# Attention scores: 64-row keys of two heads on two alternating double PSUM slots, with unread matmuls ahead of three blocks

### What does this kernel compute?

```python
# attention, on xn = layernorm(x);  B, S, E = 4, 1024, 256;  16 heads, D = 64
Q = einsum('bse,ned->nbsd', xn, WQ)
K = einsum('bse,ned->nbsd', xn, WK)
scores = einsum('nbsd,nbSd->nbsS', K, Q) / sqrt(d)
scores = triu(scores)
scores = where(scores == 0, finfo(float32).min, scores)
attn = softmax(scores, axis=-1)
inp_down = einsum('bse,ned->nbsd', xn, WV_down)
v_down = einsum('nbss,nbsd->nbsd', attn, inp_down)      # the diagonal of attn alone
s = xn + mean_n(einsum('nbsd,nde->nbse', v_down, WV_up))
# experts: top 10 of 64 x 64 product keys for each of 8 heads, gelu, weighted sum
g = silu(experts(xn))
out = x + s * g
```

### Which lines change?

The keys are no longer padded: `kT` holds both heads in 128 rows, and each head's score matmul reads 64 of them; the matmuls of the two heads alternate, and both heads of a key group become ready together. The key groups come in the order 0, 4, 1, 5, 2, 6, 7, 3. A step takes one of two double slots, PSUM tensors (0, 1) or (2, 3), in turns; a wide group (i < 4) fills two tensors, a narrow one packs both heads into one, and the projections go into the tensor that a narrow step leaves free. A block's matmuls may start when the step before last has been masked. ScalarE takes the signs of both heads of a narrow group in one instruction, and VectorE tests them in one; only group 7 is tested straight from PSUM. The keys are copied by VectorE alone. Ahead of groups 0, 6 and 3, TensorE makes four 512-wide matmuls a turn (one, two and one) whose results nothing reads.

```diff
--- before.py
+++ after.py
@@ -67,24 +67,41 @@
 INPUT_AT, FIRST_VALUES_AT = 8, 12
 BLOCKS = 2 * SB
 
-QUERY_AT, QUERY_TAKEN_AT, KEY_AT, KEY_TAKEN_AT = (3, 4), 3, (7, 8), 8
-SIGNED = [n for n in range(BLOCKS) if n not in (0, 15)]
+ORDER = (0, 4, 1, 5, 2, 6, 7, 3)
+STEPS = (0, 1, 2, 3, 4, 5, 5, 6)
+FREED_AT = (-2, 0, 2, 4, 6, 8, 8, 10)
+WIDE = SB // 2
+UNSIGNED = 7
+QUERY_AT, KEY_AT, QUERY_TAKEN_AT, KEY_TAKEN_AT = 1, 3, 3, 7
+WARM_AT = (0, 5, 7)
 SCORE_CREDIT = 5
 MASK_SLOTS = 4
 
 
-def score_slot(n):
-
-    if n < SB:
-        return (0, 1, 3)[n % 3], 0
-    return (3, 0, 1)[(n - SB) // 2 % 3], n % 2 * 512
-
-
-def slot_before(n):
-
-    if n < SB:
-        return n - 3 if n >= 3 else (-5, -3, -1)[n]
-    return n - 6 if n >= SB + 6 else SB - 3 + (n - SB) // 2
+def pairs_of(odd, step):
+
+    return (0, 1) if (odd + step) % 2 == 0 else (2, 3)
+
+
+def score_slot(v, h, odd):
+
+    mine = pairs_of(odd, STEPS[v])
+    if ORDER[v] < WIDE:
+        return mine[h], 0
+    return mine[ORDER[v] == SB - 1], h * 512
+
+
+def projected(odd):
+
+    return pairs_of(odd, STEPS[QUERY_AT])[1]
+
+
+def signs_before(v, h=0):
+
+    return sum(2 if i < WIDE else 1 for i in ORDER[:v] if i != UNSIGNED) + h
+
+
+SIGNS = signs_before(SB)
 
 
 def build(nc, x, wq, wk, wvd, wvu, fq, fb, k1, k2, w_up, w_down, out):
@@ -125,7 +142,7 @@
         wqk = sb("wqk", [P, 2, NC, P], where=first)
         qT = sb("qT", [P, 2, S], where=first)
 
-        kz = gates[:, :, :].rearrange("p f t -> p (f t)")[:, 0:4 * S].rearrange("p (o h s) -> p o h s", o=2, h=2)
+        kT = gates[:, :, :].rearrange("p f t -> p (f t)")[:, 0:2 * S].rearrange("p (o s) -> p o s", o=2)
         on_diag = sb("on_diag", [P, MASK_SLOTS, P], where=first)
         sign = sb("sign", [P, MASK_SLOTS, S], BF16, where=first)
         masked = sb("masked", [P, MASK_SLOTS, S], where=first)
@@ -198,8 +215,7 @@
         wdT_ready = sem("wdT_ready")
         proj_ready = sem("proj_ready")
         q_taken = sem("q_taken")
-        k_taken = [sem(f"k_taken{h}") for h in range(2)]
-        keys_zeroed = sem("keys_zeroed")
+        k_taken = sem("k_taken")
         signs_ready = sem("signs_ready")
         scores_ready = sem("scores_ready")
         masked_ready = sem("masked_ready")
@@ -369,46 +385,46 @@
 
             def take_queries(it, odd):
                 act.wait_ge(proj_ready, it * 2 + 1)
-                nc.scalar.mul(qT[:, odd, :], pair[2][:, :], -float(D) ** -0.5).then_inc(q_taken, 1)
-
-            def take_keys(it, odd):
-                act.wait_ge(proj_ready, it * 2 + 2)
-                act.wait_ge(keys_zeroed, 1)
-                nc.scalar.copy(kz[D:P, odd, 1, :], pair[2][D:P, :]).then_inc(k_taken[1], 1)
+                nc.scalar.mul(qT[:, odd, :], pair[projected(1 - odd)][:, :], -float(D) ** -0.5).then_inc(q_taken, 1)
 
             def attend(p, last):
                 for b in range(B):
                     it, odd = p * B + b, b % 2
 
                     def signs(n):
-                        if n not in SIGNED:
+                        v, h = n // 2, n % 2
+                        i = ORDER[v]
+                        w = S - i * P
+                        if i == UNSIGNED or (i >= WIDE and h):
                             return
-                        w = S - n // 2 * P
-                        act.wait_ge(scores_ready, it * BLOCKS + n + 1)
-
-                        act.wait_ge(masked_ready, it * BLOCKS + n - 3 + SCORE_CREDIT)
-                        k, c = score_slot(n)
-                        nc.scalar.activation(sign[:, n % MASK_SLOTS, 0:w], pair[k][:, c:c + w], ACT.Sign).then_inc(signs_ready, 1)
-
+                        act.wait_ge(scores_ready, it * SB + v + 1)
+
+                        act.wait_ge(masked_ready, it * BLOCKS + n - 3 + (i >= WIDE) + SCORE_CREDIT)
+                        k, c = score_slot(v, h, odd)
+                        if i < WIDE:
+                            nc.scalar.activation(sign[:, n % MASK_SLOTS, 0:w], pair[k][:, c:c + w], ACT.Sign
+                                                 ).then_inc(signs_ready, 1)
+                        else:
+                            nc.scalar.activation(sign[:, n % MASK_SLOTS:n % MASK_SLOTS + 2, 0:w],
+                                                 pair[k][:, :].rearrange("p (h c) -> p h c", h=2)[:, :, 0:w], ACT.Sign
+                                                 ).then_inc(signs_ready, 1)
 
                     act.wait_ge(stats_kept[odd], (p * (B // 2) + b // 2) * 3)
                     signs(0)
                     for n in range(BLOCKS):
-                        i, h = n // 2, n % 2
+                        i, h = ORDER[n // 2], n % 2
                         w = S - i * P
-                        signs(n + 1)
+                        if n + 1 < BLOCKS:
+                            signs(n + 1)
                         act.wait_ge(masked_ready, it * BLOCKS + n + 1 + SCORE_CREDIT)
                         nc.scalar.activation(masked[:, n % MASK_SLOTS, 0:w], masked[:, n % MASK_SLOTS, 0:w], ACT.Exp,
                                              bias=low_now[:, odd, i, h:h + 1], scale=-1.0,
                                              accum_out=sum_now[:, odd, i, h:h + 1]).then_inc(exp_done, 1)
                         if n == QUERY_TAKEN_AT and not (last and b == B - 1):
                             take_queries(it + 1, 1 - odd)
-                        if n == KEY_TAKEN_AT and not (last and b == B - 1):
-                            take_keys(it + 1, 1 - odd)
 
             act.sem_inc(exp_done, MASK_SLOTS)
             take_queries(0, 0)
-            take_keys(0, 0)
             with act.Fori(0, PAIRS - 1) as p:
                 attend(p, False)
             attend(PAIRS - 1, True)
@@ -549,7 +565,7 @@
             dve.wait_ge(xnT_ready, NT // 4)
             def take_keys(it, odd):
                 dve.wait_ge(proj_ready, it * 2 + 2)
-                nc.vector.tensor_copy(kz[0:D, odd, 0, :], pair[2][0:D, :]).then_inc(k_taken[0], 1)
+                nc.vector.tensor_copy(kT[:, odd, :], pair[projected(1 - odd)][:, :]).then_inc(k_taken, 1)
 
             def keep_diagonal(n, odd):
 
@@ -557,7 +573,7 @@
                 nc.vector.tensor_tensor_reduce(
                     out=on_diag[:, n % MASK_SLOTS, :], in0=masked[:, n % MASK_SLOTS, 0:P], in1=ident[:, :],
                     scale=1.0, scalar=0.0, op0=ALU.mult, op1=ALU.add,
-                    accum_out=diag_now[:, odd, n // 2, n % 2:n % 2 + 1]).then_inc(diag_done, 1)
+                    accum_out=diag_now[:, odd, ORDER[n // 2], n % 2:n % 2 + 1]).then_inc(diag_done, 1)
 
             def attend(p, last):
                 for b in range(B):
@@ -565,26 +581,38 @@
 
                     dve.wait_ge(stats_kept[odd], (p * (B // 2) + b // 2) * 3)
                     for n in range(BLOCKS):
-                        i, h = n // 2, n % 2
+                        v, h = n // 2, n % 2
+                        i = ORDER[v]
                         w = S - i * P
                         at = it * BLOCKS + n
 
-                        dve.wait_ge(exp_done, at + 1)
-                        k, c = score_slot(n)
-                        zeros = sign[:, n % MASK_SLOTS, 0:w]
-                        if n in SIGNED:
-                            dve.wait_ge(signs_ready, it * len(SIGNED) + SIGNED.index(n) + 1)
-                            nc.vector.tensor_scalar(zeros, zeros, 0.0, BIG, ALU.is_equal, ALU.mult)
+                        k, c = score_slot(v, h, odd)
+                        slot = n % MASK_SLOTS
+                        if b == 0 and n in (0, 1, 2):
+                            dve.wait_ge(exp_done, at + (1, 1, 2)[n])
+                        if i < WIDE:
+                            dve.wait_ge(signs_ready, it * SIGNS + signs_before(v, h) + 1)
+                            nc.vector.tensor_scalar(sign[:, slot, 0:w], sign[:, slot, 0:w], 0.0, BIG, ALU.is_equal, ALU.mult)
+                        elif h == 0 and i != UNSIGNED:
+                            dve.wait_ge(signs_ready, it * SIGNS + signs_before(v) + 1)
+                            nc.vector.tensor_scalar(sign[:, slot:slot + 2, 0:w], sign[:, slot:slot + 2, 0:w], 0.0, BIG,
+                                                    ALU.is_equal, ALU.mult)
+                        elif h == 0:
+                            dve.wait_ge(scores_ready, it * SB + v + 1)
+                            nc.vector.tensor_scalar(sign[:, slot:slot + 2, 0:w],
+                                                    pair[k][:, :].rearrange("p (h c) -> p h c", h=2)[:, :, 0:w], 0.0, BIG,
+                                                    ALU.is_equal, ALU.mult)
+                        if n >= MASK_SLOTS or b > 0:
+                            dve.wait_ge(exp_done, at + 1)
+                            if n >= MASK_SLOTS:
+                                keep_diagonal(n - MASK_SLOTS, odd)
+                            else:
+                                keep_diagonal(n - MASK_SLOTS + BLOCKS, 1 - odd)
```

(65 more changed lines are left out.)

### What did one profiled run look like?

How to read it: one execution, slowest core, us unless ns; L and a number is a source line. 1 busy time by engine, 2 the same in 40 slices (tenths; PEclk the granted TensorE clock), 3 DMA queues, 4 the chain that set the end, 5 groups by cost and what they waited for, 6 DMA issues and landing times.

```text
span 2958.7 us, 54135 instructions
## 1 busy us (share of the span) xinstructions
PE 2439.5 (82%) x16608; PEld 1700.5 (57%) x16608; DVE 2492.0 (84%) x10934; ACT 1385.2 (47%) x2359; POOL 246.0 (8%) x254
## 2 busy tenths in 40 slices
PE   5989889899989338888888888888888888888879
PEld 3444444344444237666676776666667767666667
DVE  4777778778777799999899999998999999989982
ACT  3878778788788322332423423324234133232331
POOL 0000000000000011010110110101101101011010
PEclk9999999999999759889898998898989988989979
DMA  5000000000010000000000000000000000000000
GB/s 153 5 1 4 1 5 4 1 4 4 1 61 1 4 1 1 9 8 2 9 1 9 9 2 9 8 2 9 1 9 9 2 9 8 2 9 2 7 8 4
DMA packets 36414, 29.65 MB, mean 10 GB/s; under 512 B 22256, under 2 KB 35568, under 8 KB 35824
## 3 DMA queue, kind: packets, MB, share of 16 engines
q1 hardware_dynamic: 36080, 25.73, 2.8%
HBM read 21.53 MB, written 4.19 MB: 9 GB/s over the span
## 4 chain that ended last, share of the span: by engine, by line
PE 43%; DVE 40%; issue 8%; ACT 4%; DVEq 3%; DMA 1%; SPq 0%; ACTq 0%; POOL 0%; POOLq 0%
PE pair L891 11%; PE pair L970 8%; PE pair L872 8%; PE pair L982 7%; DVE hot_p L751 6%; DVE hot_w L755 5%; DVE sc L643 3%; DVE best_at L647 3%; DVE chunks L804 3%; PE pair L1016 3%; DVE best_at L641 2%; DVE hot_f L749 2%; DVE best L645 2%; PE pair L957 2%; DVEq L585 2%
## 5 line engine op out<-in xcount | busy, mean ns | idle before, releaser
L891 PE MATMUL pair<-qT,gates 128*128 128x512 f32 (+3 forms) x1536 | 612.7, 526 | 103.6 <-DVE low_now L586 102.0
L982 PE MATMUL pair<-wup_sb,chunks 128*128 128x256 f32 x2048 | 511.4, 394 | 130.7 <-DVE chunks L804 95.6
L458 ACT ACTIVATE chunks<-pair 128x512 f32<-128x512 f32 x256 | 153.1, 598 | 965.8 <-PE pair L970 965.6
L982 PEld LDWEIGHTS pair<-wup_sb,chunks 128*128 128x128 f32 x2048 | 389.0, 195 | 242.6 <-DVE chunks L804 131.3
L970 PE MATMUL pair<-xnT,wdT 128*128 (+1 forms) x2048 | 489.0, 382 | 0.0
L891 PEld LDWEIGHTS pair<-qT,gates 128*128 128x128 f32 x1536 | 252.4, 196 | 357.0 <-issue 191.5
L586 DVE CUSTOM_DVE_ANT_0 masked<-pair,sign 128x512 f32<-128x512 f32 (+7 forms) x512 | 388.3, 758 | 67.4 <-issue 0.5
L401 ACT ACTIVATE masked<-masked,low_now 128x512 f32<-128x512 f32 (+7 forms) x512 | 396.0, 773 | 82.5 <-DVE low_now L586 69.8
L970 PEld LDWEIGHTS pair<-xnT,wdT 128*128 128x128 f32 x2048 | 386.7, 191 | 66.3 <-issue 17.7
L444 ACT ACTIVATE gates<-pair 128x512 f32<-128x512 f32 x256 | 270.8, 1058 | 267.6 <-PE pair L957 267.3
L957 PE MATMUL pair<-hot_w,hot_p 80*128 80x32 f16 x8192 | 253.5, 181 | 165.2 <-DVE hot_w L755 164.4
(11 more groups left out here) (115 smaller groups left out, 2817.3 us busy)
## 6 DMA issues: line engine op xcount, KB each, us to landing
gates<-in_L_attn_inputs_dram SPq DMA_DIRECT2D x4, 1024.0 KB, 9.5
wup_sb<-in_L_ffn_W_down_dram SPq DMA_DIRECT2D x1, 4096.0 KB, 18.5
wup_sb<-in_L_ffn_W_up_dram SPq DMA_DIRECT2D x1, 4096.0 KB, 12.3
x_in<-in_L_attn_inputs_dram SPq DMA_DIRECT2D x16, 256.0 KB, 2.8
out_dram<-y SPq DMA_DIRECT2D x16, 256.0 KB, 2.2
wvu_sb<-in_L_attn_WV_up_dram SPq DMA_DIRECT2D x1, 1024.0 KB, 18.9
wvd_sb<-in_L_attn_WV_down_dram SPq DMA_DIRECT2D x2, 512.0 KB, 18.9
wqk<-in_L_attn_WQ_dram SPq DMA_DIRECT2D x16, 64.0 KB, 2.2
```

Source lines behind the costliest of these rows:

```text
L891: last = nc.tensor.matmul(pair[k][:, c + at:c + at + m], kz[:, odd, h, i * P:(i + 1) * P], qT[:, odd, i * P + at:i * P + at + m], start=Tr ...
L982: last = nc.tensor.matmul(pair[3][:, j * 512:j * 512 + E], gated[:, s % 2, f % UNIT, j * P:(j + 1) * P], wup_sb[:, f, :], start=(f == 0), ...
```

### How fast was the old version?

| what | value |
|---|---|
| time, median of 3 runs | 2956.78 us (2955.59 to 2959.34) |
| profiled execution, its own time | 2960.49 us |
| its span | 2958.7 us |
| PE busy | 2439.5 us (82%) |
| DVE busy | 2492.0 us (84%) |
| ACT busy | 1385.2 us (47%) |
| PE score matmuls (L891) | 612.7 us busy, idle before them 103.6 us |
| DVE masking (L586) | 388.3 us busy, idle before it 67.4 us |
| ACT sign (L391) | 286.9 us busy, idle before it 68.5 us |
| granted TensorE clock over the span | 0.923 |

### What was predicted before the run?

TensorE was taken to starve VectorE. VectorE's 23.9 us plus stalls of 1.4 and 0.6 gave about 26.2, plus 0.5 for misses: 2.1 us less than 28.8, 32 times, 67 us, so 2890 us, range 2815 to 3010.

### What happened to the run time?

Run time stayed within half a per cent, down by 0.36%.

| | before | after |
|---|---|---|
| time, median of 9 runs | 2956.3 us | 2946.52 us (2937.11 to 2951.38) |
| ratio to before | | 0.9964, 95% interval 0.9954 to 0.9975 |
| span of the profiled execution | 2958.7 us | 2945.3 us |
| first test of wide 0 to the reciprocal behind the attention | 68.32 to 990.97: 922.7 us | 71.79 to 978.93: 907.1 us |
| from that reciprocal to the end | 1967.7 us | 1966.4 us |

A forecast was written before the change was run, and what follows sets the result against it.

The forecast's parts named there:

- a gain of 67 us: Whole attention: each of 32 turns was to take 2.1 us less, 67 us in all.
- same: Outcome in which the kernel's time stays as before; chance 0.06, beside faster 0.69 and slower 0.25.
- VectorE's own work: Masking tests in a turn: 0.8 us less by testing a sign block instead of PSUM, 0.5 by merged narrow tests.
- TensorE's busy time: TensorE per turn: from 25.6 to about 23.4 us, score matmuls 13 to 6.5 us, unread matmuls adding at most 4.3.
- side by side: Score matmuls of two heads, 64 rows each, run concurrently: twelve a turn take 6.5 us instead of 13.
- TensorE is what starves it: VectorE in the attention: its turn would be 25.2 us without starving, against 28.8, and TensorE causes the starving.
- the base of 28.8 us a turn: Attention before the change: 32 turns of about 28.8 us, from 13 turns between two key copies.
- the new waits: Two-slot stalls of about 1.4 us at wide 0 and 0.6 at wide 1, plus 0.5 for what is missed.
- 26.2 us: Attention turn after the change, about 26.2 us, before 0.5 us more for what is missed.
- 23.9 and 2.0: VectorE's unstarved turn after its savings, 23.9 us, and the stalls at wide 0 (1.4 us) and wide 1 (0.6).
- The other side: Half-height matmuls run one after another or TensorE's clock falls: stalls some 6.5 us a turn, about 3030 us; slower 0.25.

### Why the gain was a seventh of the forecast

**The main cause.** The changed kernel measured 2946.5 us against 2956.3, ratio 0.9964 (0.9954 to 0.9975), where a gain of 67 us had been forecast. The attention has four turns for each pair of heads, one for each batch element. The two inner turns did not become faster: 27.51 and 27.44 us before, 27.37 and 27.48 after. VectorE works 1.2 us less in each, but waits 1.7 us more (4.39 against 2.65 us in waits of over 0.25 us), and its small gaps shrink by the rest. The largest new wait, 1.90 us between two turns, is made by the order of ScalarE's program: the sign of the first key group of a turn stands behind the exponential of the 640-wide block that now ends the turn before. With that sign moved ahead of the exponential, the wait was 1.07 us and most inner turns took 26.5 to 26.7 us; with the unread matmul ahead of that key group taken out as well, 0.48 us and 26.0 to 26.1, and the kernel took 2911.8 us (ratio to before 0.9843, 0.9821 to 0.9866), a gain of 46.6 us. With that unread matmul alone taken out, the wait stayed at 1.90 us and the attention at 907.2 us, against 907.1.

**What held.** The direction, and the time within 2815 to 3010 us; of the chances, "same" had 0.06, which is what a change of 0.4% comes nearest to. VectorE's own work was to fall by 1.3 us a turn and fell by 1.2; TensorE's busy time was to fall by 2.2 and fell by 2.3 in the inner turns. The two heads' 64-row matmuls were to run side by side: both heads' 768-wide blocks take 1.56 us, one took 1.57 before. The Trainium skill, "TensorE: Matmul & The Clock Gate", Part 3, says that matmuls in different row groups overlap; this trace agrees, with a factor of 2.0 in float32 for two of 64 rows.

**The step that failed first: "TensorE is what starves it".** The prediction took VectorE's standstill of 3.6 us a turn (28.8 less 25.2) to be waiting for TensorE, because TensorE was busy for 25.6 of 28.8 us. In the inner turns before, the granted clock was 1.00, and VectorE's longest wait was this (timeline of before):

```profile
571.27 1.00 ACT L372 ACTIVATE qT<-pair 128x1024 f32<-128x1024 f32 x1
...
572.52 0.81 ACT L391 ACTIVATE sign<-pair 128x768 bf16<-128x768 f32 x1 [0.25 <-PE pair L891]
...
573.37 0.36 DVE L577 TENSOR_SCALAR sign<-sign 128x768 bf16<-128x768 bf16 x1 [1.45 <-ACT sign L391]
```

TensorE's scores did come last here, at 572.5. But ScalarE had been copying the queries until 572.27, so faster matmuls could have brought this sign forward by only 0.25 us of the 1.45. The next largest wait, 0.92 us, stood behind ScalarE's copy of the keys, with the scores ready at 581.71, 0.9 us before their sign:

```profile
581.49 0.22 PE L895 MATMUL pair<-triangle,ident_b 128*128 128x128 bf16 x1
...
581.55 1.01 ACT L377 COPY gates<-pair 64x1024 f32<-64x1024 f32 x1
...
582.59 0.49 ACT L391 ACTIVATE sign<-pair 128x384 bf16<-128x384 f32 x1
...
583.11 0.26 DVE L577 TENSOR_SCALAR sign<-sign 128x384 bf16<-128x384 bf16 x1 [0.92 <-ACT sign L391]
```

So halving TensorE's work could give little there. In the changed kernel with all unread matmuls taken out, the clock in two such turns was 0.88 and they still took 27.39 and 27.51 us.

**The second: the base of 28.8 us a turn.** It was a mean over whole pairs. The inner turns took 27.5; the rest were the fourth turns, 31.6 us with the end of a pair, and the first, 28.8. So 1.3 of the 3.6 us that were booked as starving were not in the inner turns at all: about 1.0 belonged to the fourth turns and 0.3 to the first. Of the 2.1 us a turn that were forecast, 1.3 are missing in an inner turn for this reason; the other 0.7 goes to what follows.

**The third: the new waits were mis-sized.** Forecast were 1.4 us ahead of the first key group, 0.6 ahead of the second wide one and 0.5 for what was missed. Measured were 1.90, 0.64 and 1.85 (0.31, 0.59, 0.44, 0.51); the small gaps between VectorE's instructions, which shrank, gave part of it back. The first was put down to TensorE (an unread matmul, then the scores, then a sign); in fact the scores were ready 0.96 us before ScalarE turned to them. Where an engine runs its instructions in order, its own queue has to be laid beside the hand-over of the buffer, at the seam of two turns too. The forecast's 26.2 us was also 0.3 above its own terms, 23.9 and 2.0.

**Where the 12 us of the profiled runs came from.** From one test of the first key group to the last one, 31 turns, the kernel won 17.4 us: 8.0 in the first turns of the pairs, 7.2 in the fourth, 2.1 in all others. In first turns TensorE did bind. In the one below, of the kernel before, at a mean granted clock of 0.88, ScalarE waited for it and VectorE for both:

```profile
541.96 0.81 ACT L391 ACTIVATE sign<-pair 128x768 bf16<-128x768 f32 x1 [1.74 <-PE pair L891]
...
542.81 0.36 DVE L577 TENSOR_SCALAR sign<-sign 128x768 bf16<-128x768 bf16 x1 [1.96 <-ACT sign L391]
```

After, the longest wait inside two of the first turns was 1.1 and 1.5 us. That the cheaper matmuls did this is read from the traces; it wasn't tried by itself, and the clock may have a part in it: the very first turn, at a clock of 1.00 in both, gained only 0.6 us (27.66 to 27.07). The split is loose, too: with the unread matmul ahead of the first key group taken out, the attention took as long, but its first turns averaged 28.4 us and its fourth 30.3, against 27.8 and 30.6. The fourth turns gained about what VectorE saved in them, 1.1 us in the one looked at; why is not shown. Of the 17.4 us, 3.5 were lost at the start (the first test of group 0 stands at 71.79 us instead of 68.32: an unread matmul, ScalarE's table load of 1.28 us and a sign come ahead of it) and 1.9 in the last turn, which ends with a 640-wide block instead of a 128-wide one; 12.0 are left.

**The other side**, a lower clock or matmuls one after another at 3030 us, did not come: the clock was 0.97 in the attention. The unread matmuls held it, as without all four it was 0.80; but even then the attention was only 4.4 us longer.

### What carries over to other kernels?

A busy share near 90% doesn't name the engine that others wait for: follow one wait of the starving engine back through the in-order engine between, and see what that one was doing. Take the base from turns that the change acts on, not from a mean that holds loop ends. When steps are reordered, look at the seam of two turns: what now comes last there stands ahead of the next turn's first step on each in-order engine, and a cost that seems free behind it (here an unread matmul) starts to count as soon as that is mended.

### What did the runs show of the hardware?

Two 64-row float32 matmuls in neighbouring instructions took as long as one of 128 rows (1.56 us for 2 x 768 columns, 1.57 for 768). Four unread 512-wide matmuls a turn lifted the granted clock in the attention from 0.80 to 0.97, at no cost in the inner turns (27.4 and 27.5 us with and without them); with ScalarE's sign moved ahead, one of them cost 0.6 us a turn. With the sign moved ahead and all unread matmuls kept, five inner turns lost 1.6 us each; in the one looked at, the granted clock was 0.83 over 10 us, a mean of its two levels, after 8.6 us at 1.00 in which TensorE was busy 6.95 us.
